# One core, a transformer block with a mixture of experts: the order of the routing, the queues of the expert loads, the gathers of the combination

### What does this kernel compute?

```python
scores = jax.nn.softmax(xf @ gate_w.T, axis=-1)
topk_w, topk_idx = jax.lax.top_k(scores, K)
flat_e = topk_idx.reshape(-1)
order = jnp.argsort(flat_e)
sorted_e = flat_e[order]
...
pos = jnp.arange(T * K, dtype=jnp.int32) - offsets[sorted_e]
buf_tok = jnp.full((E, CAP), T, jnp.int32).at[sorted_e, pos].set(sorted_tok, mode='drop')
buf_w = jnp.zeros((E, CAP), x.dtype).at[sorted_e, pos].set(sorted_w, mode='drop')
gx = xp[buf_tok]
gu = jnp.einsum('ech,ehi->eci', gx, gate_up_proj)
g, u = jnp.split(gu, 2, axis=-1)
hid = jax.nn.silu(g) * u
eo = jnp.einsum('eci,eih->ech', hid, down_proj) * buf_w[..., None]
routed = jnp.zeros((T + 1, h), x.dtype).at[buf_tok.reshape(-1)].add(eo.reshape(-1, h))[:T]
shared = jax.nn.silu(xf @ shared_gate_w.T) * (xf @ shared_up_w.T) @ shared_down_w.T
```

### Which lines change?

In the routing, the places (TensorE) and the slots (VectorE) of a batch are worked out between the pieces of the shared feed-forward, in a PSUM bank of their own; the weights of the choice and the carry follow behind the slots. In the experts, the gate/up weight stays on SyncE's queue, and the token rows and the down weight are issued by ScalarE, ahead of its copy of an earlier expert's output. In the combination, the gathers read the indices straight from `t.slot`, VectorE waits for each gather by itself instead of for all six of a tile, and the loops are written out. Some removed lines of the combination are left out.

```diff
--- before.py
+++ after.py
@@ -1598,8 +1598,6 @@
                         last = nc.tensor.matmul(pb[:, tt, :], ob[:, k, tt * P:(tt + 1) * P], wout[:, k, :], start=(k == 0), stop=(k == KD - 1))
                     last.then_inc(S["y_psum"], 1)
                 pe.wait_ge(S["y_ready"], b * TT + TT)
-
-                pe.wait_ge(S["prod_done"], b * 1 + 1)
                 for k in range(KD):
                     for tt in range(TT):
                         last = nc.tensor.transpose(pa[:, k, tt * P:(tt + 1) * P], yb[:, y, tt, k * P:(k + 1) * P], t.ident[:])
@@ -1610,28 +1608,35 @@
                     for k in range(KD):
                         last = nc.tensor.matmul(pb[:, 0, tt * E:(tt + 1) * E], yT[:, k, tt * P:(tt + 1) * P], gwT[:, k, :], start=(k == 0), stop=(k == KD - 1))
                 last.then_inc(S["logits"], 1)
+                def gate_or_up(wT, c, n, done):
+                    for k in range(KD):
+                        last = nc.tensor.matmul(pa[:, 2 * (c % 2) + n, :], wT[:, k, c * P:(c + 1) * P], yT[:, k, :], start=(k == 0), stop=(k == KD - 1))
+                    last.then_inc(S[done], 1)
+
+                def places():
+                    pe.wait_ge(S["mask_ready"], b * 1 + 1)
+                    for tt in range(TT):
+                        acc = pb[:, 1, tt * E:(tt + 1) * E]
+                        nc.tensor.matmul(acc, ones[:], carry[:], start=True, stop=False)
+                        for u in range(tt):
+                            nc.tensor.matmul(acc, ones[:], mask[:, u, :], start=False, stop=False)
+                        last = nc.tensor.matmul(acc, before[:], mask[:, tt, :], start=False, stop=True)
+                    last.then_inc(S["placed"], 1)
+
                 for c in range(NC):
                     if c >= 2:
                         pe.wait_ge(S["hidden"], b * NC + c - 1)
-                    for wT, n, done in ((sgT, 0, "gates"), (suT, 1, "ups")):
-                        for k in range(KD):
-                            last = nc.tensor.matmul(pa[:, 2 * (c % 2) + n, :], wT[:, k, c * P:(c + 1) * P], yT[:, k, :], start=(k == 0), stop=(k == KD - 1))
-                        last.then_inc(S[done], 1)
+                    gate_or_up(sgT, c, 0, "gates")
+                    if c == 1:
+                        places()
+                    gate_or_up(suT, c, 1, "ups")
                 pe.wait_ge(S["hidden"], b * NC + NC)
                 pe.wait_ge(S["lg_copied"], b * 1 + 1)
+                pe.wait_ge(S["prod_done"], b * 1 + 1)
                 for tt in range(TT):
                     for c in range(NC):
                         last = nc.tensor.matmul(pb[:, tt, :], hT[:, c, tt * P:(tt + 1) * P], sdT[:, c, :], start=(c == 0), stop=(c == NC - 1))
                     last.then_inc(S["down_done"], 1)
-
-                pe.wait_ge(S["mask_ready"], b * 1 + 1)
-                for tt in range(TT):
-                    acc = pa[:, 0, tt * E:(tt + 1) * E]
-                    nc.tensor.matmul(acc, ones[:], carry[:], start=True, stop=False)
-                    for u in range(tt):
-                        nc.tensor.matmul(acc, ones[:], mask[:, u, :], start=False, stop=False)
-                    last = nc.tensor.matmul(acc, before[:], mask[:, tt, :], start=False, stop=True)
-                last.then_inc(S["placed"], 1)
 
                 pe.wait_ge(S["added"], b * TT + TT)
 
@@ -1680,7 +1685,6 @@
         @block.vector
         def _(dve):
             dve.sem_inc(S["ld"], 1)
-            dve.sem_inc(S["prod_done"], 1)
             dve.sem_inc(S["carried"], 1)
             nc.vector.memset(ones[:], 1.0).then_inc(S["ready"], 1)
             nc.vector.memset(carry[:], 0.0).then_inc(S["ready"], 1)
@@ -1742,26 +1746,19 @@
 
                 dve.wait_ge(S["carried"], b * TT + 1)
                 dve.sem_inc(S["mask_ready"], 1)
-                for c in range(NC):
+
+                def hidden(c):
                     dve.wait_ge(S["silued"], b * NC + c + 1)
                     dve.wait_ge(S["ups"], b * NC + c + 1)
                     nc.vector.tensor_tensor(hT[:, c, :], sil[:, c % 2, :], pa[:, 2 * (c % 2) + 1, :], ALU.mult).then_inc(S["hidden"], 1)
-                dve.wait_ge(S["exps"], one)
-                nc.vector.reciprocal(rs[:], se[:]).then_inc(S["rs_done"], 1)
-                dve.wait_ge(S["rs_done"], one)
-                wk = t.wk[:, bass.ds(b, 1), :].rearrange("p o k -> p (o k)")
-                nc.vector.tensor_tensor(wk.rearrange(k24, k=K), ev[:, :, 0:K], rs[:].unsqueeze(2).broadcast_to([P, TT, K]),
-                                        ALU.mult).then_inc(S["w1_done"], 1)
-                for tt in range(TT):
-                    dve.wait_ge(S["down_done"], b * TT + tt + 1)
-                    x1 = t.x1[:, bass.ds(b * TT + tt, 1), :].rearrange("p o d -> p (o d)")
-                    nc.vector.tensor_tensor(x1, x1, pb[:, tt, :], ALU.add).then_inc(S["added"], 1)
+
+                hidden(0)
                 dve.wait_ge(S["placed"], one)
                 for tt in range(TT):
                     last = nc.vector.tensor_tensor(pr[:, tt * K:(tt + 1) * K, :], oh[:, tt * K:(tt + 1) * K, :],
-                                                   pa[:, 0, tt * E:(tt + 1) * E].unsqueeze(1).broadcast_to([P, K, E]), ALU.mult)
+                                                   pb[:, 1, tt * E:(tt + 1) * E].unsqueeze(1).broadcast_to([P, K, E]), ALU.mult)
                 last.then_inc(S["prod_done"], 1)
-                dve.wait_ge(S["prod_done"], b * 1 + 2)
+                dve.wait_ge(S["prod_done"], one)
                 nc.vector.tensor_reduce(pk[:], pr[:], AX, ALU.add).then_inc(S["pk_done"], 1)
                 dve.wait_ge(S["pk_done"], one)
                 nc.vector.tensor_scalar(valid[:], pk[:], float(CAP), None, ALU.is_lt).then_inc(S["valid_done"], 1)
@@ -1776,12 +1773,24 @@
 
                 dve.wait_ge(S["w_done"], b * 1 + 2)
                 nc.vector.tensor_copy(slot[:], sf[:]).then_inc(S["slots_ready"], 1)
+                hidden(1)
                 nc.vector.tensor_copy(t.slot[:, bass.ds(b, 1), :].rearrange("p o k -> p (o k)"), sf[:])
-                dve.wait_ge(S["w1_done"], one)
-                nc.vector.tensor_tensor(wk, wk, valid[:], ALU.mult)
                 for tt in range(TT):
                     dve.wait_ge(S["carried"], b * TT + tt + 1)
                     nc.vector.tensor_tensor(carry[:], carry[:], mask[:, tt, :], ALU.add).then_inc(S["carried"], 1)
+                dve.wait_ge(S["exps"], one)
+                nc.vector.reciprocal(rs[:], se[:]).then_inc(S["rs_done"], 1)
+                dve.wait_ge(S["rs_done"], one)
+                wk = t.wk[:, bass.ds(b, 1), :].rearrange("p o k -> p (o k)")
+                nc.vector.tensor_tensor(wk.rearrange(k24, k=K), ev[:, :, 0:K], rs[:].unsqueeze(2).broadcast_to([P, TT, K]),
+                                        ALU.mult).then_inc(S["w1_done"], 1)
+                dve.wait_ge(S["w1_done"], one)
+                nc.vector.tensor_tensor(wk, wk, valid[:], ALU.mult)
+                hidden(2)
+                for tt in range(TT):
+                    dve.wait_ge(S["down_done"], b * TT + tt + 1)
+                    x1 = t.x1[:, bass.ds(b * TT + tt, 1), :].rearrange("p o d -> p (o d)")
+                    nc.vector.tensor_tensor(x1, x1, pb[:, tt, :], ALU.add).then_inc(S["added"], 1)
 
             with dve.Fori(0, B // 2) as pair:
                 for y in range(2):
@@ -1813,10 +1822,12 @@
         block = ctx.enter_context(nc.Block())
         NL = E // U
 
-        def load(sp, e, u):
-            sp.dma_start(xg[:, u, :], t.xg_dram[bass.ds(e * CAP, CAP), :]).then_inc(w_in[u], 16)
-            sp.dma_start(wg[:, u, :, :], gate_up[bass.ds(e, 1), :, :].rearrange("o (p k) i -> p (o k) i", p=P)).then_inc(w_in[u], 16)
-            sp.dma_start(wd[:, u, :, :], down[bass.ds(e, 1), :, :].rearrange("o (q c) h -> q (o c) h", q=HC)).then_inc(w_in[u], 16)
+        def load_gate_up(queue, e, u):
+            queue.dma_start(wg[:, u, :, :], gate_up[bass.ds(e, 1), :, :].rearrange("o (p k) i -> p (o k) i", p=P)).then_inc(w_in[u], 16)
+
+        def load_rest(queue, e, u):
+            queue.dma_start(xg[:, u, :], t.xg_dram[bass.ds(e * CAP, CAP), :]).then_inc(w_in[u], 16)
+            queue.dma_start(wd[:, u, :, :], down[bass.ds(e, 1), :, :].rearrange("o (q c) h -> q (o c) h", q=HC)).then_inc(w_in[u], 16)
 
         def wait(eng, s, q, n):
 
@@ -1825,12 +1836,12 @@
         @block.sync
         def _(sp):
             for u in range(U):
-                load(sp, u, u)
+                load_gate_up(sp, u, u)
             with sp.Fori(0, NL - 1) as q:
                 for u in range(U):
 
                     wait(sp, down_done, q, u + 1)
-                    load(sp, q * U + (U + u), u)
+                    load_gate_up(sp, q * U + (U + u), u)
 
         @block.tensor
         def _(pe):
@@ -1893,9 +1904,11 @@
 
         @block.scalar
         def _(act):
+            for u in range(U):
+                load_rest(act, u, u)
```

(68 more changed lines are left out.)

### What did one profiled run look like?

One profiled execution on the slowest core, in us unless ns is written; L12 is line 12 of the kernel. 1 busy time (PEld: TensorE's weight loads), 2 busy tenths in 40 slices (PEclk: granted clock), 3 DMA queues, 4 the chain that ended last, 5 costly groups with the idle time before them and its releaser, 6 DMA issues. The chain is left out here.

```text
span 4593.6 us, 167528 instructions
## 1 busy us (share of the span) xinstructions
PE 3758.2 (82%) x68364; PEld 2471.3 (54%) x68364; DVE 2242.5 (49%) x6303; ACT 1352.8 (29%) x4238; POOL 521.7 (11%) x1085
## 2 busy tenths in 40 slices
PE   8888888888888888887999995768999799488820
PEld 3277777777777777775444442433333344244410
DVE  2155555555555555554777774235666534122123
ACT  1033333333333333332444443123444311011100
POOL 0000000000000000000222221000000024200044
PEclk8999999999999999998999997789999899799865
DMA  2150000000000000001111101111111111577756
GB/s 69 28 174 0 0 0 0 0 0 0 0 0 0 0 0 0 0 0 54 33 49 48 48 32 39 46 32 51 64 48 64 42 56 42 166 251 250 242 154 152
DMA packets 144488, 256.70 MB, mean 56 GB/s; under 512 B 25943, under 2 KB 76247, under 8 KB 142388
## 3 DMA queue, kind: packets, MB, share of 16 engines
q1 hardware_dynamic: 118388, 201.90, 13.5%
q0 software_dynamic: 21248, 53.30, 4.3%
q10 hardware_dynamic: 4800, 0.81, 0.1%
HBM read 147.89 MB, written 62.92 MB: 46 GB/s over the span
## 5 line engine op out<-in xcount | busy, mean ns | idle before, releaser
L305 PE MATMUL gru_pr<-gru_whh,h 128*4 128x128 f32 x16384 | 543.7, 273 | 229.9 <-DVE h L396 229.9
L305 PEld LDWEIGHTS gru_pr<-gru_whh,h 128*4 128x4 f32 x16384 | 388.5, 87 | 373.2 <-DVE h L396 367.1
L305 PE MATMUL gru_pz<-gru_whh,h 128*4 128x128 f32 x16384 | 542.0, 273 | 1.0 <-issue 1.0
L305 PE MATMUL gru_pn<-gru_whh,h 128*32 128x128 f32 x16384 | 541.9, 273 | 0.0
L305 PEld LDWEIGHTS gru_pn<-gru_whh,h 128*32 128x32 f32 x16384 | 458.5, 110 | 1.3
L305 PEld LDWEIGHTS gru_pz<-gru_whh,h 128*4 128x4 f32 x16384 | 438.8, 87 | 9.3 <-issue 1.2
L376 DVE STREAM_TRANSPOSE gru_tr<-gru_pr 128x128 f32<-128x128 f32 x512 | 162.2, 317 | 379.7 <-PE gru_pr L305 379.7
L340 ACT ACTIVATE gru_rn<-gru_pre 128x16 f32<-128x16 f32 x512 | 118.5, 231 | 706.7 <-DVE gru_pre L378 706.7
L280 POOL COPY gru_pick<-ident 128x4 f32 x512 | 95.9, 187 | 1686.4 <-PE gru_pz L296 1680.9
L891 DVE TENSOR_REDUCE da_mx<-da_ps 128x2 f32<-128x1024 f32 (+3 forms) x256 | 201.1, 816 | 132.6 <-PE da_ps L582 132.6
L389 DVE STREAM_TRANSPOSE gru_tz<-gru_pz 128x64 f32<-128x64 f32 x1024 | 194.5, 228 | 120.6 <-PE gru_pz L305 120.6
(11 more groups left out here) (268 smaller groups left out, 5490.5 us busy)
## 6 DMA issues: line engine op xcount, KB each, us to landing
ex_wg<-in_L_ffn_gate_up_proj SPq DMA_DIRECT2D x64, 768.0 KB, 5.2
ex_wd<-in_L_ffn_down_proj SPq DMA_DIRECT2D x64, 384.0 KB, 6.2
xg<-gru_zeros SPq DMA_DIRECT2D x4, 4096.0 KB
da_hb<-wide SPq DMA_DIRECT2D x16, 1024.0 KB, 4.7
fa_hb<-xnT SPq DMA_DIRECT2D x16, 1024.0 KB
ex_xg<-xg SPq DMA_DIRECT2D x64, 256.0 KB, 2.7
eo<-ex_eo POOLq DMA_DIRECT2D x64, 256.0 KB, 6.3
da_wg<-ahead SPq DMA_DIRECT2D x48, 256.0 KB, 4.8
```

What stands on the lines that cost most here:

```text
L305: last = nc.tensor.matmul(rows(j), of(c), whh[:, c, g, j, :], start=(c == 0 and start), stop=(c == KD - 1))
```

### What were the times without the change?

| | us |
|---|---|
| median of 3 runs | 4606.14 (4596.61 to 4607.73) |
| the profiled execution | 4595.26 |
| its span in the trace | 4593.6 |
| TensorE matmul busy | 3758.2 (82%) |
| VectorE busy | 2242.5 (49%) |
| ScalarE busy | 1352.8 (29%) |
| GpSimd busy | 521.7 (11%) |

### What did the forecast say?

The prediction took each of three successive stages to be bound by something other than its busiest engine. Savings of 22 us (routing), 20 (experts) and 29 (combination) summed to 71 us, giving 4535 us, range 4506 to 4560.

### What happened to the run time?

Faster: a run takes 1.6% less time than it did.

The changed kernel takes 4524.33 us (median of 9 runs, 4509.6 to 4542.87), the kernel before 4599.49 us (median of 10 runs). The ratio is 0.9842, with a 95% interval of 0.982 to 0.9863: about 75 us less. One of the executions further down, of the kernel with the new expert loads alone, took 6593.18 us at a granted clock of 0.55 and is left out of its median.

The account below looks back on a forecast made before the run.

Parts of the forecast that it names:

- Routing: forecast 22 us: Routing's last batch: slots ready at about 3885 instead of 3907.2 us, scatters keep their length and end last; 22 us off.
- Experts: forecast 20 us: Expert stage: two queues shorten each load's landing, 0.33 us less per step, about 20 us over 62 steps.
- the landing: Expert loads, first issue to TensorE's start: 7.27 us before, put at 6.6 with two queues.
- overlap their transfers: Expert loads: two queues save the third issue's delay and let transfers overlap, while the bytes stay.
- Combination: forecast 29 us: Combination: sixteen tiles without draining take about 157 us against 181.6; with the last sum spread, 29 us less.
- The pace: Combination: DMAs, not issues, set the spacing of tiles; 9.6 us seen before, 9.8 used for the forecast.
- summing each gather as it lands: Combination's end: the last sum spread over its gathers, counted within the 29 us.
- The way to the slower side: Expert loads: two queues slow each other and stores, landing 9.5 us, about 70 us more, time about 4625; slower 0.04.

### Why was the prediction right, and which terms were off?

The main cause of the measured outcome (4599.49 to 4524.33 us, ratio 0.9842) is that three waits on the path were cut: GpSimd's for the last batch's slots, TensorE's for the expert loads, GpSimd's for the copied indices. In the profiled pair the combination gave back 33.3 us, the experts 24.2 and the routing 19.1; the other 6.1 of its 82.7 us lie in the stretches ahead of the routing and between experts and combination. Each part alone made the kernel faster: ratio 0.995 (0.9924 to 0.9977) for the routing, 0.9947 (0.9927 to 0.9968) for the loads, 0.9903 (0.9866 to 0.994) for the combination. By the medians these are 19, 25 and 35 us, 79 together, near the 75 of the whole change. The forecast's parts added up to 71 us, for 4535 us in all (range 4506 to 4560).

**Routing: forecast 22 us, measured 22.0 at the slots and 19.1 at the stage's end.** The reasoning was that only the last batch's scatters count, that they keep their length, and that TensorE bounds the batches ahead of it. With the routing alone changed, the last slots came 36.8 us after that batch's output product started, against 58.8, and the time from the first batch's slots to the last's was 165.1 us against 163.9. Two small costs were not in the sum. The places used to run while VectorE added up the last tile; now they stand in TensorE's path, and its wait at the batch's end is 0.97 us where it was 0.56, which makes about 1.2 us over three batches. And TensorE starts 8.7 us after the first load is issued (3924.09 to 3932.78 us), against 7.0 before (3949.08 to 3956.06). This belongs to the loads and not to the routing: it is 8.5 us with the loads changed alone and 6.7 with the routing changed alone. With the down weight moved back to SyncE's queue it is 7.1. So the likely reason, not shown further, is that SyncE now issues the gate weights of the next three experts while ScalarE still issues the first ones' rows and down weights.

**Experts: forecast 20 us, measured 24.2, but not for the stated reason alone.** The forecast let two steps last as long as one step's work and one landing, which is the time from a load's first issue to TensorE's start, and had two queues shorten the landing from 7.27 to 6.6 us. That landing is the mis-sized term. Over the loads whose two steps on TensorE ran wholly at the full clock, it was 7.50 us on average before and 7.03 after: 0.47 us less and not 0.67, which by the forecast's own rule is 0.47 / 2 x 63 = 15 us. Steps at the full clock behind another such took 6.49 us on average before and 6.26 after, and 0.23 x 63 = 14.5 us says the same. (In all executions looked at, the landing was 7.42 to 7.51 us with the old loads and 7.03 to 7.17 with the new ones.) The forecast had the two queues overlap their transfers. On one queue they were in flight together as well: the three are issued within 1.04 us and land 2.7, 5.2 and 6.2 us after their issues. With two queues they got no faster: the down weight lands 6.4 us after its issue where it was 6.2, and the token rows 5.8 where they were 2.7. Only the last issue is 0.52 us sooner. With the down weight moved back to SyncE's queue, which splits the bytes 1152 to 256 KB instead of 768 to 640, TensorE idled 65.3 us in the stage, against 66.6: the split of the bytes made no difference here.

The rest of the 24.2 us, by estimate 9, is TensorE's granted clock, 0.92 of full speed on average before and 0.96 after, which the forecast left out: parts of the stage ran at 0.50 of full speed (64.8 us behind the first rise before, 23.9 after), and the same matmuls took 350.7 us before and 337.0 after. So it is in part luck that the 20 us came so close: the clock made up for what the landing fell short. (TensorE's idle time fell by 10.4 us, from 77.0 to 66.6, and its busy time by 13.8, but these are not the shares of loads and clock, because work at the lower clock takes the place of waiting: of the 3.41 us at 0.50 from 4045.32 us in the trace of before TensorE was idle for none.) That TensorE's idling brings the clock down was tested by itself. With four extra transposes ahead of each wait of the kernel before, and nothing else changed, the clock was 0.98, the 63 steps took 409.4 us instead of 427.6 to 438.1, and the kernel was faster (ratio 0.9958, 0.9941 to 0.9975). The traces say the same: in the 3.41 us ahead of each fall of the clock in the 63 steps of the eight profiled executions TensorE was idle for 1.5 to 3.2 us, and for 0.3 to 0.5 on average in the other such stretches at the full clock (1.7 at most). It fell 17, 22 and 19 times with the old loads, twice with these and their stalls filled, and 6, 4, 12 and 5 times with the new ones. It stays open why the same changed loads went with 4 to 6 falls and a clock of 0.96 and 0.97 in three executions and with 12 falls and 0.93 in another. That their stalls are shorter (6.26 - 5.27 = 1.0 us per step at the full clock, against 6.49 - 5.27 = 1.2 before) fits the fewer falls, but was not tested by itself. In the executions looked at, the old loads gave 427.8, 438.1 and 427.6 us for the 63 steps and the new ones 403.5, 402.4 and 419.0.

**Combination: forecast 29 us, measured 33.3.** The mechanism was right: GpSimd waited 43.0 us in three places for VectorE's copy of the indices, during which the gathers ran dry, and after the change it waits 0.3 us, for a buffer. With the combination alone changed, first gather to end took 148.4 us, against 181.5 to 184.7 in the executions with the old one. The pace was mis-sized: 9.8 us per tile were forecast, 9.04 were measured. Part of the 9.6 us between the first sums inside a batch came from the drain itself: GpSimd issues six gathers in 7.5 us, the time from issue to landing grows from 3.2 us to at most 10.2, and so the first tile of a drained batch is summed early; that spacing is not the rate of the DMAs. From the first gather of a batch to the first sum of its last tile 24 gathers took 39.8 us (4499.26 to 4539.07 in the trace of before); less the 3.5 us that the first takes to land, that is 1.58 us per gather, or 9.5 per tile, and 1.51 in the changed kernel (9.04 per tile). Why the gathers land a little faster there is open. The forecast also gave part of the credit to summing each gather as it lands. With the waits by the tile put back in the changed kernel, first gather to end was 152.1 us, against 148.4 to 151.4 in the three executions that wait for single gathers, so that part is worth 1 to 4 us. The loops, which are also written out now, were not run apart.

**The way to the slower side** was a landing of 9.5 us, from rows, weights and stores disturbing each other. The rows' landing did double, but in the run of the stage the load as a whole came sooner (7.03 us instead of 7.50), and the stores of the experts' outputs landed in 5.3 us instead of 6.3. Only the first expert's load came later, by 1.7 us.

### What carries over to other kernels?

Where a stage waits for its own last bookkeeping (indices, slots), look at what stands ahead of it in the list of the engine that supplies it: a copy of 0.17 us, waited for three times, cost 43 us of waiting because it stood behind the sums of a whole batch. When a load is issued at one step's end and needed two steps later, two steps last about as long as one step's work and one landing (5.27 + 7.50 = 12.8 us in the kernel before, against a measured 2 x 6.49 = 13.0), so a second queue is worth half of what it takes off the landing per step, and here that was the delay of the last issue, 0.52 us, not bandwidth. A change that alters TensorE's stalls can also alter its granted clock (0.98 with the stalls filled, 0.89 to 0.92 without): compare steps at the same clock, because idle and busy time trade against each other.

### What was not expected of the hardware?

Useless matmuls made the kernel faster: four transposes of the identity ahead of each of the waits for a load took the granted clock of the expert stage from between 0.89 and 0.92 up to 0.98. The stalls that they filled are short: in the kernel before, TensorE idled 77.0 us in 63 steps, 1.2 us per step. The clock differs between executions of the same expert code by 0.03 to 0.04, which goes with 10 to 17 us of a stage of 400; a single profile of a part of that size can therefore hide or double it. The routing varies too: with its old order, the stretch from the first output product to the last slots took 225 us at 0.99 in two profiled executions and 239 us at 0.93 in two others, and with the new order 204 us at 0.99 in all four. Why is open.
